# The product of the window probabilities with V in two token tiles with a move semaphore each, and another order of the steps on four engines

**Trace summary.** One profiled execution on the slowest core, in us unless ns is written; L12 is line 12 of the kernel. 1 busy time (PEld: TensorE's weight loads), 2 busy tenths in 40 slices (PEclk: granted clock), 3 DMA queues, 4 the chain that ended last, 5 costly groups with the idle time before them and its releaser, 6 DMA issues.

```text
span 2098.9 us, 55481 instructions
## 1 busy us (share of the span) xinstructions
PE 1912.1 (91%) x18114; PEld 1501.2 (72%) x18114; DVE 1575.7 (75%) x2298; ACT 1583.1 (75%) x3135; POOL 1460.0 (70%) x2210
## 2 busy tenths in 40 slices
PE   3999996899999999999999999999999999999985
PEld 2777774677777777777777777777777777777763
DVE  4777774677787878787878787878787878787773
ACT  2666664687888888888888888888888888888873
POOL 2323224877787878787878787878787878787770
PEclk9999998999999999999999999999999999999999
DMA  4000000111111111111111111111111111111111
GB/s 95 5 8 4 8 5 5 27 35 33 38 31 46 42 36 32 36 32 45 43 34 33 34 40 47 31 36 31 46 41 37 30 37 30 47 40 37 31 33 35
DMA packets 153863, 69.99 MB, mean 33 GB/s; under 512 B 39604, under 2 KB 152770, under 8 KB 153794
## 3 DMA queue, kind: packets, MB, share of 16 engines
q1 hardware_dynamic: 153794, 69.17, 13.3%
HBM read 19.77 MB, written 1.05 MB: 10 GB/s over the span
## 4 chain that ended last, share of the span: by engine, by line
PE 40%; SPq 24%; DMA 9%; issue 5%; ACT 3%; DVE 0%; ACTq 0%; POOL 0%; DVEq 0%; POOLq 0%
SPq L338 24%; PE PS L1226 10%; DMA pT<-pc 9%; PE PS L1156 6%; PE PS L1184 6%; PE PS L1241 5%; PE PS L1200 4%; PE PS L1296 3%; PE PS L1169 3%; ACT pc L673 3%; PE PS L1255 1%; PE PS L1193 1%; PE PS L1210 1%; PE PS L1261 0%; ACT arena L648 0%
## 5 line engine op out<-in xcount | busy, mean ns | idle before, releaser
L497 POOL TENSOR_TENSOR arena<-arena,rn 128x512 f32<-128x512 f32 x384 | 392.9, 1045 | 29.1 <-POOL rn L485 9.3
L468 POOL TENSOR_TENSOR arena<-arena 128x512 f32<-128x512 f32 x192 | 245.5, 1278 | 103.5 <-DVE arena L896 103.5
L1226 PE MATMUL PS<-pT,arena 128*64 128x160 f32 (+1 forms) x3072 | 232.7, 294 | 87.0 <-DMA pT<-pc 87.0
L889 DVE TENSOR_TENSOR arena<-PS,rot 128x1024 f32<-128x1024 f32 x192 | 234.0, 1219 | 71.5 <-ACT arena L622 60.6
L1226 PEld LDWEIGHTS PS<-pT,arena 128*64 128x64 f32 x3072 | 187.1, 137 | 136.3 <-issue 69.0
L458 POOL TENSOR_TENSOR arena<-arena,rinv 128x512 f32<-128x512 f32 x192 | 200.8, 1046 | 101.3 <-DVE rinv L924 101.2
L1184 PE MATMUL PS<-ident,arena 128*128 128x128 f32 x1536 | 238.1, 278 | 28.6 <-ACT arena L648 16.8
L469 POOL TENSOR_TENSOR arena<-arena 128x512 f32<-128x512 f32 x192 | 247.2, 1287 | 0.0
L896 DVE TENSOR_TENSOR arena<-PS,rot 128x1024 f32<-128x1024 f32 x192 | 233.4, 1216 | 1.4
L1184 PEld LDWEIGHTS PS<-ident,arena 128*128 128x128 f32 x1536 | 175.4, 141 | 80.5 <-issue 45.5
L903 DVE TENSOR_REDUCE ss<-arena 128x16 f32<-128x1024 f32 x192 | 231.9, 1208 | 0.0
(11 more groups left out here) (147 smaller groups left out, 4719.2 us busy)
## 6 DMA issues: line engine op xcount, KB each, us to landing
pT<-pc SPq DMA_DIRECT2D x1152, 32.0 KB, 1.9
w_raw<-in_L_ffn_Wqkv SPq DMA_DIRECT2D x56, 192.0 KB, 2.6
pT<-pc SPq DMA_DIRECT2D x576, 16.0 KB, 1.8
wo<-in_L_ffn_Wo SPq DMA_DIRECT2D x6, 512.0 KB, 4.1
w<-in_L_ffn_W SPq DMA_DIRECT2D x6, 341.0 KB, 3.3
sk<-xT SPq DMA_DIRECT2D x2, 512.0 KB, 6.3
result<-x_tok SPq DMA_DIRECT2D x4, 256.0 KB, 2.8
x_tok<-in_L_attn_x SPq DMA_DIRECT2D x1, 896.0 KB, 5.5
```

The source lines that it names most:

```text
L468: pool.tensor_tensor(s4[:, :, 0:hd], s4[:, :, 0:hd], r4[:, :, hd:DH], ALU.add)
L497: pool.tensor_tensor(dst, src, norm.to_broadcast([P, TT, HG, DH]), ALU.mult).then_inc(S["qn_set"], 1)
L889: dve.tensor_tensor(t1[:, g % 2].rearrange("p (u h d) -> p u h d", u=4, h=HG), qk4, cos, ALU.mult).then_inc(S["t1_set"], 1)
L1226: last = pe.matmul(PS[e * DH:(e + 1) * DH, 2, a * N + q0:a * N + q0 + n], v[:, p, g, t, h * DH:(h + 1) * DH], pT[:, k, slabs, h * WIN:(h + ...
```

**Old kernel.**

| | before |
|---|---|
| median of 3 runs (lowest to highest) | 2102.27 us (2099.93 to 2104.52) |
| the profiled execution: its own time, its span | 2100.67 us, 2098.9 us |
| busy: PE, PEld | 1912.1 us (91%), 1501.2 us (72%) |
| busy: DVE, ACT, POOL | 1575.7 us (75%), 1583.1 us (75%), 1460.0 us (70%) |
| instructions on PE | 18114 |
| transfers pT<-pc | 1152 of 32 KB, 576 of 16 KB |
| mean granted clock of PE | 0.991 of full speed |

**Computes.**

```python
def local_attention(q, k, v):              # 16 heads of 64, windows of 32 queries
    bk2, bv2 = look(bk), look(bv)          # own window and the one before: 64 keys
    sim = einsum('bhwid,bhwjd->bhwij', bq, bk2) * 8.0
    attn = softmax(where(mask, -max, sim))
    return einsum('bhwij,bhwjd->bhwid', attn, bv2)

for i in range(6):
    # attention: q, k, v = shift_tokens(x) @ Wqkv; q and k are divided by their norms,
    # scaled, and rotated by position tables (rotary)
    x = local_attention(q, k, v) @ Wo + x
    # feed-forward: layernorm of shift_tokens(x)
    a, gate = split(xn @ W1 + b1)
    x = (a * gelu(gate)) @ W2 + b2 + x
```

**Modification.** Three things are changed. First, the nine transfers of a group are issued token tile by token tile (five for the first 128 keys, four for the second), and each tile counts on a semaphore of its own; `weigh` waits for the first tile, does its eight products, waits for the second and does the others, so that its two loops change places. Secondly, the calls in the bodies of PE, ACT, DVE and POOL stand in another order. Thirdly, some calls go to another iteration: `residual`, `centre` and `last_linear` of a sequence one iteration later, `split_state`, `lead_state` and `lead_weight` one later too, and `rotate`, `rotate_cos`, `rotate_sin`, `squares` and `sum_squares` of group 0 partly to the end of the body before; the sweep starts one iteration later, and SP issues the weights of a new layer at other places. The work of each step is as before.

```diff
@@ -38,7 +38,7 @@
 TABLE_G = -0.5 * NORM_G ** 3
 NVEC = 9
 SLABS = 2 * NW + 1
-LANDED = 16 * SLABS
+LANDED = (16 * (NW + 1), 16 * NW)
 START = 32
 VLAG = 3
 AHEAD = 1
@@ -191,7 +191,7 @@
...
-        tq_mm tk_mm qT_set kz_set s_mm mx_set sub_set exp_set sum_set inv_set pn_set pt_mm pc_set moved0 moved1 o_mm o_set
+        tq_mm tk_mm qT_set kz_set s_mm mx_set sub_set exp_set sum_set inv_set pn_set pt_mm pc_set moved0 moved1 moved2 moved3 o_mm o_set
...
@@ -222,7 +222,7 @@
 
         def sweep(eng, body):
 
-            for i in range(-2, 4):
+            for i in range(-1, 4):
                 body(i, i % 2)
             with eng.Fori(4, ITERS - 2 * AHEAD, 2) as i:
                 body(i, 0)
@@ -231,9 +231,9 @@
                 body(i, i % 2)
 
 
-        def moves_done(i, g, back):
-
-            return LANDED * (2 * i + (g - back) // 2 + 1)
+        def moves_done(i, g, back, t):
+
+            return LANDED[t] * (2 * i + (g - back) // 2 + 1)
 
         def gunit(b, c, back=0):
             return b + (c - back) // GU, (c - back) % GU
@@ -332,23 +332,25 @@
                 k = g % 2
                 sp.wait_ge(S["pc_set"], done(i, g))
                 wait(sp, "o_mm", done(i, g, 2))
-                moves = [(WIN, WIN, 0, 0, 0), (2 * WIN, WIN, 0, NW, P - WIN), (3 * WIN, WIN, 0, NW + 1, 0)]
-                moves += [(t * 2 * WIN, 2 * WIN, w, t * (NW + 1) + w, (w - 1) * WIN) for t in range(TT) for w in range(1, NW)]
-                for r, n, w, slab, d0 in moves:
-                    sp.dma_start(pT[d0:d0 + n, k, slab, :], pc[r:r + n, k, w, :]).then_inc(S[f"moved{k}"], 16)
+                firsts = [(WIN, WIN, 0, 0, 0), (2 * WIN, WIN, 0, NW, P - WIN)], [(3 * WIN, WIN, 0, NW + 1, 0)]
+                for t in range(TT):
+                    moves = firsts[t] + [(t * 2 * WIN, 2 * WIN, w, t * (NW + 1) + w, (w - 1) * WIN) for w in range(1, NW)]
+                    for r, n, w, slab, d0 in moves:
+                        sp.dma_start(pT[d0:d0 + n, k, slab, :], pc[r:r + n, k, w, :]).then_inc(S[f"moved{2 * t + k}"], 16)
 
             for i in range(ITERS):
                 l, b = i // B, i % B
                 for g in range(NG):
-                    place(i, g)
-                    if l and (b, g) == (0, 0):
+                    if l and (b, g) == (0, 1):
                         sp.wait_ge(S["f_y"], B * l)
                         load_wo(l)
                     if l and (b, g) == (1, 2):
                         sp.wait_ge(S["f_am"], 2 * B * l)
                         load_w1(l)
+                    if l and (b, g) == (1, 3):
                         sp.wait_ge(S["f_y2"], B * l)
                         load_w2(l)
+                    place(i, g)
                 if i + B + 2 < (DEPTH + 1) * B:
                     sp.wait_ge(S["split_lo"], B + i + 1)
                     load_piece((i + B + 2) // B % DEPTH, b + 2 & (B - 1), i % 2)
@@ -497,19 +499,19 @@
                 pool.tensor_tensor(dst, src, norm.to_broadcast([P, TT, HG, DH]), ALU.mult).then_inc(S["qn_set"], 1)
 
             def body(i, p):
-                rotate(i, 0)
                 inverse_norms(i, 0)
                 apply_norms(i, 0, 0)
                 apply_norms(i, 0, 1)
+                split_weight(i, p)
                 rotate(i, 1)
                 normalise_probs(i - 1, 3)
                 inverse_norms(i, 1)
                 apply_norms(i, 1, 0)
+                split_state(i + 1, 1 - p)
                 apply_norms(i, 1, 1)
-                split_weight(i, p)
                 rotate(i, 2)
+                inverse_norms(i, 2)
                 normalise_probs(i, 0)
-                inverse_norms(i, 2)
                 apply_norms(i, 2, 0)
                 apply_norms(i, 2, 1)
                 rotate(i, 3)
@@ -517,7 +519,7 @@
                 inverse_norms(i, 3)
                 apply_norms(i, 3, 0)
                 apply_norms(i, 3, 1)
-                split_state(i + 2, p)
+                rotate(i + 1, 0)
                 normalise_probs(i, 2)
             sweep(pool, body)
 
@@ -669,7 +671,8 @@
                     return
                 k = g % 2
                 act.wait_ge(S["pt_mm"], done(i, g))
-                wait(act, f"moved{k}", moves_done(i, g, 2))
+                for t in range(TT):
+                    wait(act, f"moved{2 * t + k}", moves_done(i, g, 2, t))
                 act.activation(pc[:, k].rearrange("p w (h n) -> p h w n", h=HG),
                                PS[:, 6, :].rearrange("p (h w n) -> p h w n", h=HG, w=NW), ACT.Copy).then_inc(S["pc_set"], 1)
 
@@ -716,43 +719,43 @@
             act.wait_ge(S["cleared"], 1)
 
             def body(i, p):
-                squares(i, 0)
-                centred_squares(i - 2)
+                lead_weight(i, p)
                 take_queries(i - 1, 3)
                 take_outputs(i - 1, 0, 1 - p)
                 take_keys_T(i - 1, 3)
-                take_probs(i - 1, 2)
-                take_values(i, 0, p)
                 guess_norms(i, 0)
                 squares(i, 1)
-                guess_deviation(i - 2)
+                take_values(i, 0, p)
+                take_probs(i - 1, 2)
+                centred_squares(i - 2)
+                exponentials(i - 1, 3)
                 take_outputs(i - 1, 1, 1 - p)
                 take_queries(i, 0)
-                exponentials(i - 1, 3)
+                guess_deviation(i - 2)
                 take_keys_T(i, 0)
+                squares(i, 2)
+                guess_norms(i, 1)
                 take_values(i, 1, p)
-                guess_norms(i, 1)
-                squares(i, 2)
+                lead_state(i + 1, 1 - p)
                 finish_norm(i - 2)
+                guess_norms(i, 2)
                 take_outputs(i - 1, 2, 1 - p)
+                take_probs(i - 1, 3)
+                take_queries(i, 1)
                 exponentials(i, 0)
-                take_queries(i, 1)
-                take_probs(i - 1, 3)
                 take_keys_T(i, 1)
-                guess_norms(i, 2)
+                squares(i, 3)
                 take_values(i, 2, p)
-                squares(i, 3)
                 gelu(i - 2)
-                take_outputs(i - 1, 3, 1 - p)
+                take_probs(i, 0)
                 take_queries(i, 2)
-                take_probs(i, 0)
                 exponentials(i, 1)
                 take_keys_T(i, 2)
+                take_outputs(i - 1, 3, 1 - p)
+                guess_norms(i, 3)
+                squares(i + 1, 0)
+                take_probs(i, 1)
                 take_values(i, 3, p)
-                guess_norms(i, 3)
-                lead_weight(i + 1, 1 - p)
-                take_probs(i, 1)
-                lead_state(i + 2, p)
                 exponentials(i, 2)
             sweep(act, body)
 
@@ -981,33 +984,33 @@
                 last.then_inc(S["f_new"], 1)
 
             def body(i, p):
-                rotate_sin(i, 0)
-                gated(i - 3, 1)
-                sum_squares(i, 0)
+                residual(i - 2, p)
                 row_max(i - 1, 3)
                 rotate_cos(i, 1)
                 rotate_sin(i, 1)
                 sum_squares(i, 1)
                 row_sum(i - 1, 3)
+                gated(i - 3, 1)
                 scale_centred(i - 2)
+                new_state(i - 3, 1 - p)
+                sum_squares(i, 2)
+                rotate_cos(i, 2)
                 row_max(i, 0)
-                rotate_cos(i, 2)
-                new_state(i - 3, 1 - p)
                 rotate_sin(i, 2)
-                sum_squares(i, 2)
+                take_gates(i - 2)
                 row_sum(i, 0)
-                take_gates(i - 2)
                 take_last_gate(i - 2)
                 rotate_cos(i, 3)
+                row_max(i, 1)
                 rotate_sin(i, 3)
                 gated(i - 2, 0)
-                row_max(i, 1)
                 sum_squares(i, 3)
                 row_sum(i, 1)
-                residual(i - 1, 1 - p)
                 row_max(i, 2)
+                rotate_cos(i + 1, 0)
+                rotate_sin(i + 1, 0)
                 row_sum(i, 2)
-                rotate_cos(i + 1, 0)
+                sum_squares(i + 1, 0)
             sweep(dve, body)
 
             for q in range(4):
@@ -1214,18 +1217,18 @@
                 if not live(i):
                     return
                 k = g % 2
-                pe.wait_ge(S[f"moved{k}"], moves_done(i, g, 0))
                 later = done(i, g) + VLAG
                 pe.wait_ge(S["v_set"], min(later, NG * ITERS) if isinstance(i, int) else later)
                 wait(pe, "o_set", done(i, g, 1))
-                for a in range(PR):
-                    for t, q0, slabs in ((0, 0, slice(0, NW + 1)), (1, P, slice(NW + 1, SLABS))):
+                for t, q0, slabs in ((0, 0, slice(0, NW + 1)), (1, P, slice(NW + 1, SLABS))):
+                    pe.wait_ge(S[f"moved{2 * t + k}"], moves_done(i, g, 0, t))
+                    for a in range(PR):
                         for e in range(2):
```

(30 more changed lines are left out.)

**Predicted.** PE, busy 91%, was taken to bound the kernel. Most of 1.35 us of move waits and part of the turn wait, less 0.4 us for second waits and some new waits, made 1.1 us per iteration, 53 us: 2049 us, 8 in 10 2015 to 2100.

**Outcome.**

| | before | after |
|---|---|---|
| median (lowest to highest), 4 runs each | 2103.39 us (2099.93 to 2109.73) | 2032.12 us (2031.78 to 2033.86) |
| profiled execution: its own time, its span | 2100.67, 2098.9 us | 2032.31, 2030.5 us |
| busy: PE, PEld | 1912.1 (91%), 1501.2 (72%) | 1906.3 (94%), 1505.6 (74%) |
| busy: DVE, ACT, POOL | 1575.7, 1583.1, 1460.0 us | 1555.2, 1586.4, 1457.3 us |
| mean granted clock of PE | 0.991 | 0.986 |

What follows compares the result with a forecast made beforehand.

Steps and rivals of the forecast that it cites:

- PE bounds the loop and idles 1.69 us an iteration: PE's waits in one mid-loop iteration: 0.77 and 0.58 us for moves, 0.34 us at a turn; 81 us over 48 iterations.
- The new order puts more PE work between the transpose of the probabilities and the product: From turn_probs to weigh: some 1.9 us more PE work for group 3, all four groups about 8.7 us or more apart.
- the other part of this step: ACT's copy of the probabilities now stands where PE has just finished the transpose; no size of its own.
- Waiting by tile: At weigh: the first eight products need four moves fewer, 2.6 us earlier; the second half still waits for the last move.
- Each product pays 0.1 us for its second wait: At each weigh: a second wait costs an estimated 0.1 us, 0.4 us per iteration given back.
- The wait at the turn goes in part: PE's 0.34 us wait for ACT before a turn was expected to go in part.
- new waits of a few tenths appear: In the loop: the new order is tight for POOL and DVE, so some new waits of a few tenths of a us.
- The way to the other side: At project: late rotate_sin from DVE and POOL's late norms cost 2 us, moves give back 1.7; 2117 us; slower had chance 0.17.
- The net of a mid-loop iteration: Gain per loop iteration after what is given back: about 1.1 us, 53 us in all.

**Why the prediction held, and which of its terms were mis-sized.**

The main cause of the outcome (2103.39 to 2032.12 us, ratio 0.966) is that PE, which sets the pace, no longer waits for the moves of the probabilities ahead of its product with V: from 577 to 1950 us these waits fell from 55.9 to 8.4 us, and in the filling of the loop before that from 15.5 to 0.9 us. Three changes that take away most or all of these waits, each without the others, gave most of it: the split by tile alone 58.5 us (2043.59 us), the new order with all products held for the last move 58 us (2043.95 us), and three calls moved in the old order 44 us (2057.94 us). With both tile waits put in front of all products, and the split kept otherwise in the old order, the time was 2107.55 us, none of it left. The gains of split and order do not add up (117 us as a sum, 71 together), because they remove the same waits.

Point by point:

- *PE bounds the loop and idles 1.69 us an iteration for two moves and one turn, 81 us in all, the most that there is.* PE's busy time hardly moved (1912.1 to 1906.3 us) while the time fell by 71 us, so the gain was idle time in the main. The 81 us were counted from one iteration in mid-loop; the first six held more than that, and gave 15.0 us together, 2.5 us each.
- *The new order puts more PE work between the transpose of the probabilities and the product, for group 3 above all.* Held for group 3: 8.44 us became 9.87 us (7.33 and 9.40 without the waits in it), and the product starts without a wait. The groups do come to a similar distance, 8.77 to 9.87 us. For group 0 that was a shorter one (8.92 us, 11.23 before), and its wait went by the other part of this step, ACT's copy placed where PE has just finished the transpose: it starts 0.80 us after the start of the transpose instead of 3.69 us. What counts is the way from the copy to the product, 7.75 and 7.54 us before and 9.23 and 8.12 us after, against 7.52 us from the copy's start to the landing of the last move.
- *Waiting by tile helps by letting the first eight products start earlier, though the second half still waits for the last move; no time of its own was put on it.* The mechanism was right, and this was the step that was seen too small. With the split alone the first eight products, some 0.6 us, are done when the last move lands; at two products with V that is 1.2 us an iteration, and the mean iteration fell by 1.24 us. Of the 0.77 and 0.58 us that PE waited, pauses of 0.12 and 0.19 us ahead of the second tile are left.
- *Each product pays 0.1 us for its second wait, 0.4 us an iteration.* Missed: no row stood behind the 0.1 us, and no run shows such a cost. The sixteen products take 1.20 us with one wait and with two, in the kernel after and in the kernel with both waits in front; the 7 us that the latter takes more than the kernel before lie in one longer wait for moves (0.93 us instead of 0.77 for group 3). So this term, 0.4 us an iteration or 19 us in all, was too large by its whole size.
- *The wait at the turn goes in part, new waits of a few tenths appear.* The turn's wait went whole (13.3 us between 577 and 1950 us, after it none is listed). One new wait came, 0.47 us in most iterations, 19.5 us in that stretch.
- *The way to the other side: DVE, held at new_state by the later contract, delivers rotate_sin late, and projection waits, 2 us an iteration.* That mechanism is the new wait; its price was 0.47 us, not 2, and no wait for POOL's norms stands beside it between 577 and 1950 us. With new_state put two calls later the projection no longer waited, which shows the cause, but the next user of that bank, gates, waited 0.99 us and the kernel took 2044.19 us.

The net of a mid-loop iteration, forecast at 1.1 us, is 1.20 us in the two timelines and 1.34 us as a mean over 41.75 iterations. The listed waits account for 1.09 us of the 1.34 (69.2 us in 38.9 iterations, 27.9 us in 40.5); where the other 0.25 us lie is open. The 0.24 us more than forecast make 10 us of what lies between the 53 us forecast and the 68.4 us between the profiled executions (71 us between the medians); the first six iterations give 8.4 us (15.0 us, where six times 1.1 us are 6.6), the time ahead of them 1.5 us, and the end takes 4.1 us back.

In DMA: Bandwidth & Descriptors, section Rules for kernel authors, the Trainium skill advises to issue a transfer early, compute meanwhile and wait for it late. The trace agrees: with the product of group 3 7.75 us behind ACT's copy PE waited 0.77 us for the last move, with 9.23 us it did not wait.

Why the order, beyond what the split gives alone, is worth 12 us more is known only by place: of the 16.4 us between the two profiled executions 8.9 us lie in the first six iterations, 4.3 us in the 41.75 after them and 2.8 us at the end. The profiled execution of the split alone was 5.1 us above the median of its runs, so these figures are rather too large. Which of the many calls that were moved brings them was not tried.

**What to carry to other kernels.**

When the bounding engine waits for a chain of small transfers, measure the way from the start of the chain (here ACT's copy) to its consumer on that engine, and compare it with the chain's length (here 7.5 us). An earlier start of the chain, more work ahead of the consumer, or a consumer split so that half of it needs only the first transfers all take away the same idle time, so do not add their gains. The split gains at each wait at most the time of the products that it frees, here 0.6 us. An engine that runs its calls in order can make it look as if one wait were the cause of the next: compare the distances between calls, and not only their start times. What the queue issues ahead of the chain, here the weights of a new layer, lengthens it. Before a call is put later to free its engine, look for every user of the buffer that it releases.

**What was not expected of the hardware.**

The end of the launch, which has little work for PE, became 4.1 us longer (49.5 to 53.6 us from the last scores on) though its waits did not grow (17.7 to 14.7 us). In the kernel after the granted clock of PE falls in it. Windows of the kernel after (us; busy time and instructions of PE, PEld, DVE, ACT and POOL; granted clock; DMA share; GB/s), then its PE timeline:

```profile
1990.00:2000.00 10.00, 5.08 (x31) 3.48 (x31) 1.47 (x4) 4.46 (x5) 0.00 (x0) 0.96 0.11 26
2000.00:2010.00 10.00, 8.90 (x20) 5.78 (x20) 2.70 (x7) 1.72 (x5) 0.00 (x0) 0.53 0.00 0
```

```profile
1998.51 0.66 PE L1229 MATMUL PS<-pT,arena 128*64 128x128 f32 x8 [2.80 <-DMA pT<-pc]
1999.86 3.78 PE L1244 MATMUL PS<-arena,wo 128*128 128x256 f32 x8 [0.70 <-ACT arena L685]
```

After waits of 2.80 and 0.70 us the eight products of `project_out` took 3.78 us, where they take 1.89 us in the loop: 0.53 of full speed is nearly the lower level, 1.2 GHz. The Trainium skill, in TensorE: Matmul & The Clock Gate, Part 1, has a clock gate with these two levels that activity releases; the doubled time agrees. Before, the clock of the last 50 us stayed at 0.83 or higher in every 10 us. In the last 10 us the clock was 0.50 in all five kernels that ended faster, and 0.86 or 0.87 in the kernel before and in the split with its waits in front; the end took 52.8 to 56.4 us in the five and 49.5 us in the two. Why the kernels differ in this was not tried.
